# Joining neighbouring score steps in TensorE's order: four wide products, then four narrow ones

**Trace summary.** How to read it: one execution, slowest core, us unless ns; L and a number is a source line. 1 busy time by engine, 2 the same in 40 slices (tenths; PEclk the granted TensorE clock), 3 DMA queues, 4 the chain that set the end, 5 groups by cost and what they waited for, 6 DMA issues and landing times. The chain is left out here.

```text
span 776.4 us, 19033 instructions
## 1 busy us (share of the span) xinstructions
PE 729.4 (94%) x6025; PEld 497.7 (64%) x6025; DVE 598.0 (77%) x2759; ACT 554.2 (71%) x876; POOL 509.5 (66%) x616
## 2 busy tenths in 40 slices
PE   3798999999999999999999999999999999999895
PEld 1476466676766666676766667676766667676663
DVE  3978688797878889797888879797877979786242
ACT  5255558768595977869596877869596776959684
POOL 4145575858577585857677584857758585757764
PEclk8567899999999999999999999999999999999998
DMA  6511310303121120313122030312121030310100
GB/s 207 200 32 35 109 37 18 131 30 118 44 106 55 60 88 17 129 33 117 46 102 58 22 127 16 126 37 110 51 88 59 18 128 21 115 33 22 26 1 29
DMA packets 55213, 54.36 MB, mean 70 GB/s; under 512 B 27816, under 2 KB 35304, under 8 KB 55112
## 3 DMA queue, kind: packets, MB, share of 16 engines
q1 hardware_dynamic: 55112, 53.12, 21.0%
HBM read 12.20 MB, written 4.19 MB: 21 GB/s over the span
## 5 line engine op out<-in xcount | busy, mean ns | idle before, releaser
L969 DVE CUSTOM_DVE_ANT_0 ps<-ps,causal 128x256 f32<-128x256 f32 (+1 forms) x928 | 297.5, 393 | 26.1 <-PE ps L646 24.3
L1116 POOL TENSOR_SCALAR_AFFINE_SELECT pt<-pt 128x512 f32<-128x512 f32 x256 | 160.4, 636 | 105.0 <-ACT pt L819 100.0
L1163 POOL TENSOR_TENSOR hlo<-hf,hhi 128x512 fp32r<-128x512 f32 x128 | 164.0, 1287 | 95.7 <-ACT hhi L903 94.3
L819 ACT ACTIVATE pt<-ps 128x768 f32<-128x768 f32 x256 | 194.9, 808 | 31.1 <-PE ps L686 28.1
L893 ACT ACTIVATE hf<-ps,vec_sb 128x512 f32<-128x512 f32 x128 | 86.2, 684 | 99.6 <-PE ps L604 99.6
L598 PE MATMUL ps<-hhi,h_hi 128*128 128x512 f32 x496 | 146.3, 416 | 0.4 <-ACT hhi L903 0.3
L604 PE MATMUL ps<-hlo,h_hi 128*128 128x512 f32 x496 | 138.7, 398 | 1.7 <-POOL hlo L1169 0.7
L969 DVE DVE_READ_ACCUMULATOR2_ANT m<- 128x1 f32 x928 | 131.0, 141 | 0.0
L604 PEld LDWEIGHTS ps<-hlo,h_hi 128*128 128x128 f32 x496 | 93.4, 188 | 28.0 <-POOL hlo L1169 5.9
L703 PE MATMUL ps<-pt,vst 128*32 128x256 f32 (+1 forms) x2048 | 105.7, 335 | 0.1
L598 PEld LDWEIGHTS ps<-hhi,h_hi 128*128 128x128 f32 x496 | 85.3, 188 | 20.9 <-ACT hhi L903 0.7
(11 more groups left out here) (116 smaller groups left out, 1115.5 us busy)
## 6 DMA issues: line engine op xcount, KB each, us to landing
ks<-k_hi SPq DMA_DIRECT2D x30, 256.0 KB
qs<-q_hi SPq DMA_DIRECT2D x30, 256.0 KB
xT<-in_x SPq DMA_DIRECT2D x16, 256.0 KB, 2.8
x_tok<-in_xtok SPq DMA_DIRECT2D x16, 256.0 KB, 2.8
num<-raw SPq DMA_DIRECT2D x64, 64.0 KB, 2.0
den<-sums SPq DMA_DIRECT2D x128, 32.0 KB, 1.8
out<-o_tok SPq DMA_DIRECT2D x16, 256.0 KB, 2.2
ks<-k_lo SPq DMA_DIRECT2D x15, 256.0 KB
```

The costliest lines, as they stand in the source:

```text
L819: nc.scalar.activation(pt[u][:, c:c + 2, :], ps[:, first:last + 1, 0:3 * P], ACT.Exp).then_inc(t_free.sem, 1)
L969: part = nc.vector.tensor_tensor_reduce(ps[:, bank, cols], ps[:, bank, cols], mask, 1.0, LOWEST, ALU.add, ALU.max, m32[b][:, it, c + e, u: ...
L1116: nc.gpsimd.affine_select(out=diag, in_=diag, compare_op=ALU.is_ge, fill=0.0, base=0, pattern=[[0, 2], [0, 2], [1, P]], channel_multiplier ...
L1163: nc.gpsimd.tensor_tensor(h_lo[layer % 2][:, m, :], hf[:, n % 4, :], h_hi[layer % 2][:, m, :].bitcast(F32), ALU.subtract).then_inc(hlo_rea ...
```

**Old kernel.**

- time, median of three runs: 780.16 us
- span of the profiled execution: 776.4 us
- TensorE matmuls busy: 729.4 us (94%)
- TensorE weight loads busy: 497.7 us (64%)
- VectorE busy: 598.0 us (77%)
- ScalarE busy: 554.2 us (71%)
- GpSimd busy: 509.5 us (66%)

**Reference program.**

```python
Q, K, V = (split_heads(x @ W.T + b) for W, b in ((Wq, bq), (Wk, bk), (Wv, bv)))   # 16 heads of 8
scores = einsum('bhid,bhjd->bhij', Q, K) / sqrt(8)
delta = t[:, None] - t[None, :]
scores = where(delta < 0, -inf, scores - delta)
attn = softmax(scores, axis=-1)
x = layernorm(x + einsum('bhij,bhjd->bhid', attn, V) @ Wo.T + bo)
h = silu(x @ w1.T * s1) * (x @ w2.T * s2)
h = gelu(h @ h1.T * sh1)
h = gelu(h @ h2.T * sh2)
x = layernorm(x + h @ w3.T * s3)
```

**Change tried.** New step kinds `s2` and `st2` cover steps n and n + 1: one wait, for the banks of the later step, then the wide products of four heads, then their narrow ones; each step is still signalled after its second narrow product. In each slot six neighbouring pairs of `s` and seven of `st` become joined steps, and four steps `s` and two steps `st` stay single. `st` and `st2` both run wide products first, where `st` ran narrow, wide, narrow, wide; `start=True` moves to the wide product. In the fill, three pairs of `s` and five of `st` are joined. The other engines' lists are unchanged.

```diff
 PE_ORDER = [
-    ("u", 3, -2), ("s", 0, 0, 0), ("s", 0, 1, 0), ("pv", 1, 2, -1), ("pv", 1, 3, -1), ("s", 0, 2, 0),
...
+    ("u", 3, -2), ("s2", 0, 0, 0), ("pv", 1, 2, -1), ("pv", 1, 3, -1), ("s", 0, 2, 0),
+    ("h", 1, 0, -2), ("s2", 0, 3, 0), ("h", 1, 1, -2), ("h", 1, 2, -2), ("s2", 0, 5, 0), ("h", 1, 3, -2), ("s", 0, 7, 0), ("wo", -1), ("s", 1, 0, 0), ("h", 2, 0, -2), ("mT", 0, 0),
+    ("s2", 1, 1, 0), ("h", 2, 1, -2), ("s", 1, 3, 0), ("h", 2, 2, -2), ("s2", 1, 4, 0), ("x1t", -1), ("h", 2, 3, -2), ("s2", 1, 6, 0), ("qq", 1), ("g", 0, -1),
+    ("u", 0, -1), ("w3h", -2), ("st2", 0, 0, 0), ("qk", 1), ("w3l", -2), ("st2", 0, 2, 0), ("u", 1, -1), ("g", 1, -1), ("mT", 1, 0), ("st2", 0, 4, 0),
+    ("pv", 0, 0, 0), ("pv", 0, 1, 0), ("st2", 0, 6, 0), ("zt", 2, -2), ("g", 2, -1),
+    ("u", 2, -1), ("st2", 1, 0, 0), ("pv", 0, 2, 0), ("st", 1, 2, 0), ("g", 3, -1),
+    ("pv", 0, 3, 0), ("st2", 1, 3, 0), ("qv", 1), ("st", 1, 5, 0), ("pv", 1, 0, 0),
+    ("st2", 1, 6, 0), ("pv", 1, 1, 0),
...
-                        elif kind == "s":
+                        elif kind in ("s", "s2"):
...
+                            steps_of = (n,) if kind == "s" else (n, n + 1)
...
-                            wait_max_banks(pe, HP * b + n, q)
+                            wait_max_banks(pe, HP * b + steps_of[-1], q)
                             heads = []
+                            for i in steps_of:
+                                for e, bank in enumerate(SCORE[i % 2]):
...
                             for bank, qr, kr in heads:
                                 pe.matmul(ps[:, bank, 0:T], qr[:, P:T], kr, start=True, stop=False,
                                           skip_group_check=True)
-                            for bank, qr, kr in heads:
-                                last = pe.matmul(ps[:, bank, T:T + P], qr[:, 0:P], kr[:, 0:P], start=False,
+                            for h, (bank, qr, kr) in enumerate(heads):
+                                part = pe.matmul(ps[:, bank, T:T + P], qr[:, 0:P], kr[:, 0:P], start=False,
                                                  stop=True, skip_group_check=True)
-                            last.then_inc(s_full.sem, 1)
+                                if h % 2:
+                                    part.then_inc(s_full.sem, 1)
...
-                        elif kind == "st":
+                        elif kind in ("st", "st2"):
...
-                            wait_exp_banks(pe, HP * b + n, q)
-                            for e, bank in enumerate(banks):
...
-                                pe.matmul(ps[:, bank, 0:P], kr[:, P:T], qr[:, P:T], start=True, stop=False,
+                            wait_exp_banks(pe, HP * b + steps_of[-1], q)
...
+                            for bank, qr, kr in heads:
+                                pe.matmul(ps[:, bank, P:P + T], kr[:, 0:P], qr, start=True, stop=False,
                                           skip_group_check=True)
-                                last = pe.matmul(ps[:, bank, P:P + T], kr[:, 0:P], qr, start=False,
+                            for h, (bank, qr, kr) in enumerate(heads):
+                                part = pe.matmul(ps[:, bank, 0:P], kr[:, P:T], qr[:, P:T], start=False,
                                                  stop=True, skip_group_check=True)
-                            last.then_inc(t_full.sem, 1)
+                                if h % 2:
+                                    part.then_inc(t_full.sem, 1)
```

More of the change, by code:

```diff
@@ L626, in run @@
                             last.then_inc(q_full.sem, 1)
-                        elif kind == "s":
+                        elif kind in ("s", "s2"):
                             _, b, n = s
-                            u, banks = n // 2, SCORE[n % 2]
+                            steps_of = (n,) if kind == "s" else (n, n + 1)
                             if (n, q) == (0, 0):
@@ L634, in run @@
                                 stacked.wait(pe, q - 1)
-                            wait_max_banks(pe, HP * b + n, q)
+                            wait_max_banks(pe, HP * b + steps_of[-1], q)
                             heads = []
-                            for e, bank in enumerate(banks):
[L638 to L641, removed]
+                            for i in steps_of:
+                                for e, bank in enumerate(SCORE[i % 2]):
+                                    c = 2 * (i % 2) + e
+                                    rows = slice(32 * c, 32 * c + 32)
+                                    heads.append((bank, qs[p][rows, i // 2, b * T:(b + 1) * T],
+                                                  ks[p][rows, i // 2, b * T:(b + 1) * T]))
                             for bank, qr, kr in heads:
@@ L672, in run @@
                             last.then_inc(mT_full.sem, 1)
-                        elif kind == "st":
+                        elif kind in ("st", "st2"):
                             _, b, n = s
-                            u, banks = n // 2, SCORE[n % 2]
+                            steps_of = (n,) if kind == "st" else (n, n + 1)
                             if n == 0:
                                 m_sent.wait(pe, q, 2 * b + 2)
-                            wait_exp_banks(pe, HP * b + n, q)
[L679 to L682, removed]
-                                pe.matmul(ps[:, bank, 0:P], kr[:, P:T], qr[:, P:T], start=True, stop=False,
+                            wait_exp_banks(pe, HP * b + steps_of[-1], q)
+                            heads = []
+                            for i in steps_of:
+                                for e, bank in enumerate(SCORE[i % 2]):
+                                    c = 2 * (i % 2) + e
+                                    rows = slice(32 * c, 32 * c + 32)
+                                    heads.append((bank, qs[p][rows, i // 2, b * T:(b + 1) * T],
+                                                  ks[p][rows, i // 2, b * T:(b + 1) * T]))
+                            for bank, qr, kr in heads:
+                                pe.matmul(ps[:, bank, P:P + T], kr[:, 0:P], qr, start=True, stop=False,
                                           skip_group_check=True)
-                                last = pe.matmul(ps[:, bank, P:P + T], kr[:, 0:P], qr, start=False,
+                            for h, (bank, qr, kr) in enumerate(heads):
+                                part = pe.matmul(ps[:, bank, 0:P], kr[:, P:T], qr[:, P:T], start=False,
                                                  stop=True, skip_group_check=True)
-                            last.then_inc(t_full.sem, 1)
+                                if h % 2:
+                                    part.then_inc(t_full.sem, 1)
                         elif kind == "pv":
```

**Forecast.** TensorE, busy 49.44 us of 50, was taken to bound the steady slots. Wide-first order gives 6.3 us in 14 slots plus 1.4 in the fill, 7.7; less a third, about 5 remain: 775 us, range 767 to 783.

**After the run.** The edit cost 0.77% of the run time.

The changed kernel took 785.05 us (median of four runs, 783.88 to 786.7) against 779.35 us for the kernel before (four runs, 778.05 to 780.32): ratio 1.0077, interval 1.0064 to 1.0089. It is slower by 5.7 us, and the prediction of 775 us, faster, was wrong in direction.

The account below looks back on a forecast made before the run.

Parts of the forecast that it names:

- TensorE bounds the slot: Steady slots: TensorE, busy 49.44 us of 50, has no room, so time off its order comes off the end.
- The wide-first order saves 0.05 us a place: Exponential steps: 0.42 us falls to 0.37; 6.3 us over 14 slots, 1.4 us in the fill, 7.7 us together.
- A third was taken off: Exponential half: part of the 7.7 us turns into TensorE waiting for ScalarE's exponentials; about 5 us remain.
- Joining itself saves TensorE nothing: Joined pairs: no gain expected, since joining neither shortens the second step nor drops a matmul.
- Joining costs TensorE nothing: Pairs split by a wait: joined one ends when the second did; only the first step's consumer starts about 0.2 us later.
- The way to the slower side: Score half: six joined pairs delay VectorE's maxima 0.2 us each, 1.2 us a slot; 790 us; chance of slower 0.17.

Follow-up runs that it names:

- the order alone: Against the kernel before: no step joined, in the fill neither, and exponential steps run wide before narrow; 774.58 us, ratio 0.9938.

**Why the prediction was wrong.**

The main cause: a joined step waits once, until both pairs of PSUM banks have been read. The score steps, which VectorE reads, and the exponential steps, which ScalarE reads, alternate between just these two pairs, so the join takes the double buffering away: TensorE waits until VectorE (score half) or ScalarE (exponential half) has read everything, and then that engine waits for TensorE. Over 168 us VectorE's waits for score products rose from 5.0 to 7.3 us when only the score steps were joined, and ScalarE's for exponential products from 2.7 to 3.5 us when only the exponential steps were, each against the order alone. With the joint wait kept and the products put back in the order of single steps the kernel took 784.85 us (778.84 for the kernel before in the same runs), against 785.05 for the change; with no step joined but the exponential steps wide first it took 774.58, against 779.42 before. So the joint wait costs 10 to 11 us, and the wide-first order gives 4.8.

- **TensorE bounds the slot** (it was busy 49.44 us of 50): right as far as the order goes, which alone shortened the slot from 44.10 to 43.78 us. But TensorE was not the only limit: in the kernel before, too, the weights of one projection in each slot waited for VectorE (1.0 us in four waits over 168 us), and TensorE could stay busy only while one bank pair was free to work on.
- **The wide-first order saves 0.05 us a place, 7.7 us in all, of which about 5 remain**: the mechanism is right, and the size is in part luck. The single step fell from 0.42 to 0.37 us, and the order alone gave 4.8 us. A slot gave 0.32 us, 14 of them would be 4.5, and that leaves about 0.3 us for the fill, where 1.4 was counted. In the first two stretches of 50 us of the kernel before TensorE had been busy only 31.83 and 45.44 us, so time taken off its order there need not come off the end. A third was taken off for TensorE waiting for ScalarE, but with the order alone that wait of its weight loads stayed at 2.9 us in eight waits. What a slot lacked of the 0.45 us, it lacked mainly at two of the nine places: a pair split by a wait (0.55 us before, 0.54 with the new order), and the pair ahead of the value projection (0.44 and 0.50), whose weights then waited for VectorE.
- **Joining itself saves TensorE nothing**: right. Two single neighbours with their banks free took 0.39 us before the next group, a joined pair 0.38.
- **Joining costs TensorE nothing, since the joined step ends when the second one did**: this is the step that failed. It looked at one pair as if the consumer's later start ended there. The consumer starts late and ends late, and what waits for it next starts late too: the next joined step (0.41 us there) and the projection behind it (0.28 us later than before, counted from the group behind the first pair). VectorE's distance from one small operation to its next maximum grew from 0.54 to 0.82 us at one such pair. In the sum this term stood at zero. Measured, joining the exponential steps added 5.6 us to the order alone, joining the score steps 5.5, and both together 10.5.
- **The way to the slower side** (six score pairs hold VectorE back 0.2 us each, 1.2 us a slot, 790 us): the right mechanism for one half, and mis-sized: score steps joined alone added 0.35 us to a slot (43.78 to 44.13), not 1.2. Two of the six score pairs carry that half's loss as far as the noise lets one see: with those two single the kernel took 779.82 us, with all six single 780.2. And it left out the exponential half, which lost as much, through ScalarE: three neighbouring pairs of exponentials took 4.19 us from first to third instead of 3.96.

A join costs where the second pair of banks is freed late. A slot has six joined pairs at which the trace shows TensorE waiting for their banks. With five of these taken apart the kernel took 777.18 us, 1.7 us under the kernel before, where the change was 5.7 us over it. The sixth was left joined. The last 3 us to the order alone lie, as far as the traces show, where the last exponential pair of a slot meets the first score pair on the same banks: TensorE needs 1.36 us there instead of 1.07, of which the exponential join makes 0.19 and the score join 0.10, each seen with only that half joined. No run took only these two pairs apart, so that this is the whole of the 3 us is not shown.

**What to carry to other kernels.**

Two steps that alternate on two buffers are a double buffer; joined under one wait they are a single one, and the engine that reads them can run dry once a pair. It need not: here two of six score pairs cost 5 us and the other four nothing that could be measured. Before joining, look in the trace for pairs that a wait already splits: four of the six places at which TensorE waited after the join were such pairs. The gain to set against that is zero if neighbours already overlap. A delay that costs TensorE nothing at the pair itself can come back at the next place that waits for the delayed engine. Ending a group with its shorter product let the next full-width group start 0.05 us earlier here: that part of the change, taken alone, made this kernel 0.6% faster.

**What the runs showed of the hardware.**

Four matmuls in the four groups of 32 rows ran side by side in 0.39 to 0.40 us, where two of them took 0.38. The Trainium skill says that matmuls of small contractions, each in a row group of its own, run concurrently (TensorE: Matmul & The Clock Gate, section "Why this matters for your kernels"), and the trace agrees.

Not expected: this overlap reached over other matmuls in the program's order. With the joint wait and the products step by step, the program has the first step's two narrow products ahead of the second step's wide ones; the records have all four wide products of the pair within 0.40 us from 400.62 on; a single one takes 0.38 us, so by an estimate the last started by about 400.64, and a view of the trace that ends there does hold all four. The first narrow one started at 400.85. The Trainium skill (the same page, section "The mechanism" in Part 3) says that matmuls start and end strictly in program order. The starts recorded here differ, and the measurement decides: for the time of this kernel it made no difference, as the eight products cost 0.39 us in this order and 0.38 with all wide ones first.
